# An attention kernel's projections in 64x64 tiles, with the second half of the features one quad behind

**Trace summary.** How to read it: one execution, slowest core, us unless ns; L and a number is a source line. 1 busy time by engine, 2 the same in 40 slices (tenths; PEclk the granted TensorE clock), 3 DMA queues, 4 the chain that set the end, 5 groups by cost and what they waited for, 6 DMA issues and landing times.

```text
span 207.3 us, 6381 instructions
## 1 busy us (share of the span) xinstructions
PE 199.0 (96%) x2124; PEld 76.1 (37%) x2124; DVE 175.0 (84%) x1083; ACT 105.7 (51%) x304; POOL 69.1 (33%) x124
## 2 busy tenths in 40 slices
PE   7999999999999999999999999999999999999763
PEld 3422333343433434343434334333434334343431
DVE  1458588989899898989899898989898998999970
ACT  2245355535465455555365553555454654546733
POOL 7910331816060422406060513315060604224710
PEclk9999999999999999999999999999999999999996
DMA  6999999797969798897979797987969795000000
GB/s 178 412 426 410 414 421 408 261 352 237 323 228 332 246 313 293 260 348 236 317 255 328 219 335 256 309 315 245 340 227 322 234 345 209 0 2 3 3 0 0
DMA packets 10225, 53.72 MB, mean 259 GB/s; under 512 B 1105, under 2 KB 2001, under 8 KB 10194
## 3 DMA queue, kind: packets, MB, share of 16 engines
q1 hardware_dynamic: 9906, 52.95, 71.6%
q10 hardware_dynamic: 288, 0.37, 0.6%
HBM read 53.32 MB, written 0.00 MB: 257 GB/s over the span
## 4 chain that ended last, share of the span: by engine, by line
PE 94%; ACT 2%; DVE 2%; issue 1%; ACTq 0%; DVEq 0%
PE hist_ps L411 46%; PE key_ps L426 22%; PE score_ps L438 12%; PE attn_ps L456 8%; PE score_ps L381 2%; ACT hidden L319 1%; DVE scratch L571 1%; PE hist_ps L469 1%; PE score_ps L487 1%; PE score_ps L495 1%; ACT x L335 1%; PE hist_ps L480 1%; ACT result L347 0%; DVE kept L558 0%; PE key_ps L456 0%
## 5 line engine op out<-in xcount | busy, mean ns | idle before, releaser
L319 ACT ACTIVATE hidden<-key_ps,query 128x200 f32<-128x200 f32 x252 | 87.1, 428 | 54.0 <-PE key_ps L426 53.8
L558 DVE SCALAR_TENSOR_TENSOR kept<-item,lens,hist_ps 128x200 f32<-128x200 f32 x256 | 92.7, 416 | 9.7 <-PE hist_ps L411 9.7
L411 PE MATMUL hist_ps<-history,params 128*64 128x400 f32 x512 | 100.3, 512 | 0.1
L571 DVE CUSTOM_DVE_ANT_0 scratch<-attn_ps,kept 128x200 f32<-128x200 f32 x244 | 75.2, 358 | 0.2 <-PE attn_ps L456 0.2
L426 PE MATMUL key_ps<-kept,params 64*64 64x400 f32 x504 | 54.8, 506 | 0.5 <-DVE kept L558 0.2
L411 PEld LDWEIGHTS hist_ps<-history,params 128*64 128x64 f32 x512 | 31.0, 136 | 64.4 <-issue 62.5
L264 POOL TENSOR_SCALAR attn<-weights,inv_sum 128x200 f32<-128x200 f32 x17 | 7.4, 435 | 121.3 <-DVE inv_sum L586 121.3
L438 PE MATMUL score_ps<-hidden,wv_rows 128*32 128x200 f32 x512 | 25.2, 336 | 1.3 <-ACT hidden L319 1.2
L327 ACT ACTIVATE weights<-scores,neg_max 128x200 f32<-128x200 f32 x17 | 7.9, 462 | 33.0 <-DVE neg_max L580 33.0
L456 PE MATMUL attn_ps<-parts,spread 64*64 64x200 bf16 x488 | 22.3, 258 | 0.0
L438 PEld LDWEIGHTS score_ps<-hidden,wv_rows 128*32 128x32 f32 x512 | 15.0, 109 | 16.1 <-ACT hidden L319 11.1
(11 more groups left out here) (67 smaller groups left out, 55.8 us busy)
## 6 DMA issues: line engine op xcount, KB each, us to landing
history<-history_dram SPq DMA_DIRECT2D x63, 800.0 KB, 5.2
history<-history_dram SPq DMA_DIRECT2D x2, 400.0 KB, 4.7
candT<-candidates_dram SPq DMA_DIRECT2D x1, 256.0 KB, 5.5
params<-parameters_dram SPq DMA_DIRECT2D x1, 248.5 KB, 12.4
params<-parameters_dram ACTq DMA_DIRECT2D x1, 226.5 KB, 2.6
lens_raw<-lengths_dram ACTq DMA_DIRECT2D x1, 136.5 KB, 3.7
probability<-result SPq DMA_DIRECT2D x1, 2.0 KB
```

The source lines that it names most:

```text
L319: act.activation(hidden[:, g % HID_SLOTS, v, :], banks[:, v, at * SEQ:(at + 1) * SEQ], ACT.Relu, bias=query[:, 2 * g + v:2 * g + v + 1]).t ...
L411: product = pe.matmul(hist_ps[64 * h:64 * h + 64, g % 2, 0:QCOLS], param("wi"), history[:, slot, h, 2 * at:2 * at + 2, :].rearrange("f p s ...
L558: dve.scalar_tensor_tensor(out=kept[:, g % KEPT_SLOTS, u, :], in0=item[:, :], scalar=pair_len[:, col:col + 1], in1=hist_ps[:, g % 2, u * S ...
L571: dve.tensor_tensor_reduce(scratch[:, at, v, :], banks[:, at, v * SEQ:(v + 1) * SEQ], kept[:, q % KEPT_SLOTS, v, :], 1.0, 0.0, ALU.mult, A ...
```

**Old kernel.**

- time, median of 3 runs: 211.29 us (210.03 to 211.59)
- span of the profiled execution (its own device time is not recorded): 207.3 us
- TensorE matmul (PE) busy: 199.0 us, 96%
- TensorE weight load (PEld) busy: 76.1 us, 37%
- VectorE (DVE) busy: 175.0 us, 84%
- ScalarE (ACT) busy: 105.7 us, 51%
- GpSimd (POOL) busy: 69.1 us, 33%
- chain of waits that ended last: PE 94%: projections 46%, keys 22%, scores 12%, spread 8%

**Reference program.**

```python
cand = candidate_features @ Wi + bi
hist = history_features @ Wi + bi            # (512, 200, 128) @ (128, 64)
qh, kh = cand @ Wq, hist @ Wk
scores = jax.nn.relu(qh[:, None, :] + kh) @ Wv
mask = seq[None, :] < history_length[:, None]
attn = jax.nn.softmax(jnp.where(mask, scores, -1e9), axis=1)
interest = jnp.einsum('bs,bse->be', attn, hist)
avg = jnp.sum(hist * mask[:, :, None], axis=1) / lens
x = jnp.concatenate([interest, cand, avg], axis=1)
# three layers relu(bn(x @ W + b)), then sigmoid(x @ Wo + bo)
```

**Change tried.** A projection of a quad is split by the contracted features: products of features 0-63 are started in the quad's bank, and products of features 64-127 are added in the same bank one quad later, issued right behind the first half of the next quad. All are 64x64 tiles. The first two quads are still projected whole. `hist_ps` has three banks and `score_ps` one; z1, z2 and z3 of the MLP move into `hist_ps`. Keys run two units behind instead of one, between the two projections of a unit; scores and spread change places and run one unit later, and attention runs eight units behind instead of seven. VectorE's order follows.

```diff
@@ -23,6 +23,8 @@
 SB_QUADS = 8
 SB_UNITS = SB_QUADS // 2
 UNIT_PAIRS = 4
+HIST_BANKS = 3
+FIRST_HALVED = 2
 SB_START = (*range(0, UNITS - SB_UNITS, SB_UNITS), UNITS - 4, UNITS - 2, UNITS)
 SUPERBLOCKS = len(SB_START) - 1
 LAST = SUPERBLOCKS - 1
...
@@ -30,9 +32,10 @@
 KEPT_SLOTS = 20
 HID_SLOTS = 2 * SB_QUADS
-DELAY = 7
-
-SCORE_AT = SB_UNITS + 1
+DELAY = 8
+KEY_LAG = 2
+
+SCORE_AT = SB_UNITS + KEY_LAG
 SCORED_IN = {SB_START[j] + SCORE_AT: j for j in range(LAST - 1)}
 WARMUPS = 8
...
@@ -43,7 +46,7 @@
 FREE_AT = UNITS - DELAY
-PART_UNITS = FREE_AT
+PART_UNITS = FREE_AT + 2
 MLP_PARTS = (slice(0, UNIT_PAIRS * PART_UNITS), slice(UNIT_PAIRS * PART_UNITS, HALF))
 PARAM_COLS = {}
...
@@ -122,15 +125,15 @@
         table_loader = sb("table_loader", [1, 1])
         result = sb("result", [1, 2, HALF])
-        hist_ps = psum("hist_ps", [128, 2, 512])
+        hist_ps = psum("hist_ps", [128, HIST_BANKS, 512])
         key_ps = psum("key_ps", [128, 2, 512])
-        score_ps = psum("score_ps", [128, 2, 512])
+        score_ps = psum("score_ps", [128, 512])
         attn_ps = psum("attn_ps", [128, 2, 512])
         w1 = param("w1").rearrange("p (c n) -> p c n", c=3)
-        z1 = hist_ps[:, :, 0:HALF]
-        z2, z3, z4 = (score_ps[0:n, j % 2, :].rearrange("p (h n) -> p h n", h=2)
-                      for n, j in ((HID2, LAST - 1), (HID3, LAST - 1), (1, LAST)))
+        z1 = hist_ps[:, 0:2, 0:HALF]
+        z2, z3, z4 = (bank.rearrange("p (h n) -> p h n", h=2)
+                      for bank in (hist_ps[0:HID2, 2, :], hist_ps[0:HID3, 2, :], score_ps[0:1, :]))
         def superblock(unit):
             j = sum(start <= unit for start in SB_START) - 1
...
@@ -141,7 +144,7 @@
         def key_banks(unit):
-            return hist_ps if unit == UNITS - 1 else key_ps
+            return hist_ps[:, 0:2, :] if unit == UNITS - 1 else key_ps
         warmup_cleared = sem("warmup_cleared")
         early_landed = sem("early_landed")
...
@@ -164,6 +167,7 @@
         query_ready = sem("query_ready")
         cand_product = sem("cand_product")
         cand_ready = sem("cand_ready")
+        half_projected = sem("half_projected")
         hist_ready = sem("hist_ready")
         masked_summed = sem("masked_summed")
         key_ready = sem("key_ready")
...
@@ -355,7 +359,7 @@
             act.wait_ge(bias_ready, 1)
             act.activation(query[:, :], attn_ps[:, 0, 0:HALF], ACT.Identity, bias=query_bias[:, 0:1]).then_inc(query_ready, 1)
             act.wait_ge(cand_product, 1)
-            act.activation(cand[:, :], score_ps[:, 0, 0:HALF], ACT.Identity, bias=param("bi")).then_inc(cand_ready, 1)
+            act.activation(cand[:, :], score_ps[:, 0:HALF], ACT.Identity, bias=param("bi")).then_inc(cand_ready, 1)
             act.wait_ge(query_ready, 1)
             for unit in range(UNITS):
                 if unit + 1 in SCORED_IN:
...
@@ -377,8 +381,8 @@
         @block.tensor
         def _(pe):
-            def keep_busy(bank=1):
-                pe.matmul(score_ps[:, bank, 0:QCOLS], warmup[:, 0:128], warmup[:, :], start=True, stop=True)
+            def keep_busy():
+                pe.matmul(score_ps[:, 0:QCOLS], warmup[:, 0:128], warmup[:, :], start=True, stop=True)
             def queries():
                 for name in ("wk2", "wq2"):
...
@@ -394,24 +398,39 @@
                                             start=True, stop=True)
                 product.then_inc(query_product, 1)
                 for h in range(2):
-                    product = pe.matmul(score_ps[64 * h:64 * h + 64, 0, 0:HALF], param("wi"),
+                    product = pe.matmul(score_ps[64 * h:64 * h + 64, 0:HALF], param("wi"),
                                         candT[:, h, :, :].rearrange("f g v -> f (g v)"), start=True, stop=True)
                 product.then_inc(cand_product, 1)
-            def project(g):
-                unit, at = divmod(g, 2)
-                slot = unit % LOAD_SLOTS
-                if g == 0:
-                    pe.wait_ge(first_quad_landed, 16)
-                elif at == 0 or g == 1:
-                    pe.wait_ge(batch_landed[slot], 16 * (unit // LOAD_SLOTS + 1))
-
-                wait(pe, masked_summed, 2 * (g - 1))
+            def whole_project(g):
+                pe.wait_ge((first_quad_landed, batch_landed[0])[g], 16)
                 for h in range(2):
-                    product = pe.matmul(hist_ps[64 * h:64 * h + 64, g % 2, 0:QCOLS], param("wi"),
-                                        history[:, slot, h, 2 * at:2 * at + 2, :].rearrange("f p s -> f (p s)"),
+                    product = pe.matmul(hist_ps[64 * h:64 * h + 64, g, 0:QCOLS], param("wi"),
+                                        history[:, 0, h, 2 * g:2 * g + 2, :].rearrange("f p s -> f (p s)"),
                                         start=True, stop=True)
                 product.then_inc(hist_ready, 1)
+
+            def half_project(g, half):
+                unit, at = divmod(g, 2)
+                rows = slice(64 * half, 64 * half + 64)
+                for h in range(2):
+                    product = pe.matmul(hist_ps[64 * h:64 * h + 64, g % HIST_BANKS, 0:QCOLS], param("wi", rows),
+                                        history[rows, unit % LOAD_SLOTS, h, 2 * at:2 * at + 2, :].rearrange("f p s -> f (p s)"),
+                                        start=(half == 0), stop=(half == 1), skip_group_check=True)
+                product.then_inc((half_projected, hist_ready)[half], 1)
+
+            def project(g):
+
+                unit, at = divmod(g, 2)
+                if at == 0 and g < QUADS:
+                    pe.wait_ge(batch_landed[unit % LOAD_SLOTS], 16 * (unit // LOAD_SLOTS + 1))
+                if g < QUADS:
+                    wait(pe, masked_summed, 2 * (g - HIST_BANKS + 1))
+                    half_project(g, 0)
+                if g > FIRST_HALVED:
+
+                    pe.wait_ge(half_projected, g - FIRST_HALVED)
+                    half_project(g - 1, 1)
             def keys(unit):
                 first = 2 * unit % KEPT_SLOTS
...
@@ -431,11 +450,11 @@
                 start, end = SB_START[j], SB_START[j + 1]
                 pe.wait_ge(relu_done, UNIT_PAIRS * end)
-                wait(pe, max_ready, j - 1)
+                wait(pe, max_ready, j)
                 for k in range(end - start):
                     for c in range(4):
                         quad = (2 * (start + k) + c // 2) % HID_SLOTS
-                        product = pe.matmul(score_ps[32 * c:32 * c + 32, j % 2, 0:SEQ], wv_rows[:, c % 2, k, :],
+                        product = pe.matmul(score_ps[32 * c:32 * c + 32, 0:SEQ], wv_rows[:, c % 2, k, :],
                                             hidden[:, quad, c % 2, :], start=(k == 0), stop=(start + k == end - 1))
                 product.then_inc(scored, 1)
...
@@ -482,8 +501,6 @@
                     product.then_inc(z1_ready, 1)
                 if stage == 2:
                     pe.wait_ge(x1_ready, n + 1)
-
-                    pe.wait_ge(max_ready, LAST)
                     pe.matmul(z2[:, :, pairs], param("w2"), x1[:, :, pairs], start=True, stop=True).then_inc(z2_ready, 1)
                 if stage == 3:
                     pe.wait_ge(x2_ready, n + 1)
...
@@ -505,41 +522,45 @@
                 keep_busy()
             for unit in range(UNITS):
-                project(2 * unit)
                 if unit == 0:
+                    whole_project(0)
                     for _ in range(GAP_WARMUPS):
                         keep_busy()
-                project(2 * unit + 1)
-                if unit == 0:
+                    whole_project(1)
                     queries()
+                else:
+                    project(2 * unit)
+                    if unit >= KEY_LAG:
+                        keys(unit - KEY_LAG)
+                    project(2 * unit + 1)
+                if unit >= DELAY:
+                    if unit == DELAY:
+                        pe.wait_ge(spread_made, 1)
+                    spread_attn(unit - DELAY)
                 if unit in SCORED_IN:
                     if unit == SCORE_AT:
                         pe.wait_ge(wv_ready, 1)
                         pe.wait_ge(cand_ready, 1)
                     score(SCORED_IN[unit])
-                if unit >= DELAY:
-                    if unit == DELAY:
-                        pe.wait_ge(spread_made, 1)
-                        pe.wait_ge(query_ready, 1)
-                    spread_attn(unit - DELAY)
-                if unit >= 1:
-                    keys(unit - 1)
             first = UNITS - DELAY
+            project(QUADS)
+            keys(UNITS - 2)
+            spread_attn(first)
             score(LAST - 1)
             keys(UNITS - 1)
-            spread_attn(first)
             spread_attn(first + 1)
+            spread_attn(first + 2)
             score(LAST)
-            spread_attn(first + 2)
+            spread_attn(first + 3)
             mlp_stage(0, 0)
-            spread_attn(first + 3)
```

(56 more changed lines are left out.)

**After the run.** Run time went up by 1.2%.

The changed kernel takes 213.31 us (median of 14 runs, 211.51 to 214.13), the kernel before 210.86 us (median of 14, 209.88 to 212.11). The ratio is 1.0117, 95% interval 1.0089 to 1.0144: slower by 1.2%. The traced execution of the kernel before is a quick one (span 207.3 us; later executions of it had spans of 207.3 to 209.5 us), so the two traces differ by more than the medians do, by 4.1 us.

A forecast was written before the change was run, and what follows sets the result against it. TensorE's order of work was taken to bound the steady stretch, VectorE's work capping the gain. 211.3 - 6.5 (steady stretch) - 0.5 (before 40 us) + 1.0 (ends) = 205.3 us, range 199.5 to 212.

The forecast's parts named there:

- The step that failed: Steady stretch: VectorE's unchanged work caps the gain at 10 us; its waits take some, so 6.5 us is won.
- The price of a change of form: TensorE, each unit: 0.14 + 0.12 = 0.26 us lost at two changes between 128x64 and 64x64; at most 16 us over 62 units.
- The ends: Start and drain: unpaired half projections 0.7 us together and a longer drain about 0.3 us, adding 1.0 us.
- 0.5 us won before 40 us: Before 40 us: the DMA share is 0.97, so little is won there, 0.5 us.
- the unpaired half: Either end: an unpaired half projection, each about 0.34 us over its share, 0.7 us together.
- The rival: Each of 128 quads: second half's semaphore wait opens about 0.08 us, giving 218 us; slower by over 1% had chance 0.17.

**Why the prediction was wrong.**

**The main cause.** The change was forecast at 205.3 us and took 213.31, against 210.86 before. What it meant to take away, it took away: with the same order and 128x64 projections the kernel took 227.63 us at 2.78 us a unit, with 64x64 projections an unhindered unit takes 2.19 us, which is 0.15 us for each of four changes of form. But a superblock fell only from 11.51 to 11.46 us. TensorE left the lead to VectorE, and VectorE's period, 10.66 us of work and 0.80 us of waiting behind each score, is as long as TensorE's had been. Close under it stand two more rings (loops of waits that close on themselves): keys, relu, keys at 2.45 to 2.49 us a unit, the old pace, and GpSimd's split before the first spread. Letting keys start while relu still reads the other key bank left 11.456 us; lightening VectorE alone (attended sums over half of the positions) 11.32; both 11.15; both and a split of three operations instead of five 10.99 us, 203.5 us in all. In the kernel before, the lightened VectorE changed nothing in this stretch (11.51 us).

**The step that failed.** The prediction allowed VectorE's idle time, 130 - 119.97 = 10 us, as an upper bound, and took 6.5 us of it as won, which leaves 3.5 us for VectorE's waits. The bound held and the share was wrong: 0.6 us over twelve superblocks was won, because VectorE's waits only went from 10.0 us to 9.3 us in the 130 us; they changed their place from the scores to the projections behind them. A score holds TensorE for 1.5 us in either kernel. The third projection bank gives no more room, since one bank is always half filled: by the code of both kernels complete projections run about one quad ahead of VectorE in either kernel. So VectorE runs dry behind each score. That the score's burst and this depth make the waits is read from the traces and the code; no run changed the burst, the one with a full third bank (128x64 projections put back) was held by TensorE, and the 64x64 halves in the old order were not tried. An engine's idle time is a bound on the gain only; whether it can be had depends on what it waits for.

**The price of a change of form** was about right: 0.14 and 0.12 us were read from gaps in the trace of the kernel before, 0.15 us came out when all four changes were put back. The Trainium skill, "TensorEngine Tiling (Array Packing)", section Key Properties, says that changing the tiling mode drains TensorE. The runs here show a price at each change, 0.15 us, which that page does not give; that a drain makes it, no run shows. The same page of the Trainium skill, section PSUM Bottleneck, warns that tiling speeds up TensorE and not the emptying of PSUM. The runs here agree in part: VectorE and ScalarE, which read what TensorE writes, hold the stretch (11.46 us; 11.15 with VectorE lightened and the key banks freed one by one). But what was taken from VectorE was attended sums, and no run made the emptying of the projection banks itself faster.

**The ends** were the other wrong terms. The prediction put them at +1.0 us, and at 0.5 us won before 40 us; they came to about +3: 2.45 us slower in all, with 0.6 us won between quads 16 and 112. (In the two traces the parts below add up to 4.7 us; where the quick execution of the kernel before saved the difference is not known.) At the start 1.9 us are lost by quad 16; with whole projections in the same order that loss is gone (the masked sum of quad 16 starts at 29.28 us against 31.24, and 29.36 in the kernel before), so the half-quad lag makes it. A quad is complete only with the next projection group: quad 16 with the one at 30.27 us, behind a group of keys at 29.58 us. The prediction counted the unpaired half there, 0.34 us, and not that the results come one group later. Toward the last quad 1.7 us more are lost. By the traces part of that is VectorE's mean, 0.45 + 0.40 us in both kernels: now that VectorE sets the pace, TensorE waits 0.91 us behind it, where the kernel before loses 0.14 us. The timeline of the changed kernel:

```profile
182.00 0.45 DVE L612 SCALAR_TENSOR_TENSOR average<-count,params,hist_sum 128x232 f32<-128x232 f32 x1
182.49 0.40 DVE L615 TENSOR_TENSOR average<-average,inv_len 128x232 f32<-128x232 f32 x1
183.72 0.90 PE L417 MATMUL hist_ps<-history,params 64*64 64x400 f32 x8 [0.91 <-DVE kept L579]
```

Behind the last quad 1.15 us are lost between these two traces, of which some 0.8 us is TensorE's clock (the last section). How the rest divides between the longer attention delay and the new order of the tail was not tested.

**The rival** named for a slower end, a wait of each second half for its first at 0.08 us a quad, was not the cause: with VectorE lightened and the keys' wait cut, the projection that follows a spread directly took 0.68 us, about two steps of 0.34 us, and the unit 2.19 us. Its premise, that the gaps are no matter of form, fell with the 128x64 projections put back (0.59 us for four changes of form). So the chance given to a slower end came true by luck, for another reason.

**What to carry to other kernels.**

Before paying for a faster engine, write down the period of every ring beside it (work and waits of each engine in one period, each buffer from writing to being free again), not its idle share: here 11.46, 11.32, 11.15 and 10.99 us a superblock followed one another, and removing one moved the period only by the distance to the next. Ask of idle time what it waits for: here most of it stood behind a burst on the other engine, and it stayed (10.0 us, then 9.3) when the burst and the usable depth of the buffers stayed. A software pipeline that lags one step more has a price at the ends, here 1.9 us at the start, even where the steady part gains next to nothing.

**What was not expected of the hardware.**

In a projection group two of the four 64x64 tiles start sums in one bank while the other two add to sums in another. This costs nothing that shows: the eight records of a projection group take 0.67 us, as the eight of keys do, which add to nothing (starts at 107.29, 107.96 and 108.63 us in the changed kernel). In the last microseconds TensorE waits 1.42 and 0.55 us for VectorE and ScalarE between its short products, and its granted clock falls to the lower level, 1.2 GHz (0.50 from 204 us to the end in the kernel before, a mean of 0.59 over the last 7.4 us here). In the traced execution of the changed kernel the last layer's product took 1.70 us where it took 0.92 us in the kernel before, so there the clock had fallen ahead of it (a granted clock of 0.50 from 205.50 us on), where in the kernel before it was 1.00 until 203.50 us and 0.86 in the half microsecond behind that, in which the product ended.

```profile
205.06 0.41 PE L499 MATMUL hist_ps<-attended,params 64*128 64x24 f32 x4 [1.42 <-DVE attended L592]
206.02 0.45 PE L504 MATMUL hist_ps<-x,params 128*64 128x48 f32 x2 [0.55 <-ACT x L339]
206.40 1.70 PE L512 MATMUL score_ps<-x,params 32*1 32x464 f32 x2
```

In the changed kernel with keys started earlier the same product took 1.07 us, and the clock fell while it ran (1.00 until 206.40 us, 0.71 up to 207.00). The place where the clock falls may be part of the spread among runs of one kernel; that was not shown.
